# Graph attention on eight cores: another order of the five stores, and the four engines' instruction orders laid anew

**Profiler page.** How to read it: one execution, slowest core, us unless ns; L and a number is a source line. 1 busy time by engine, 2 the same in 40 slices (tenths; PEclk the granted TensorE clock), 3 DMA queues, 4 the chain that set the end, 5 groups by cost and what they waited for, 6 DMA issues and landing times.

```text
span 109.4 us, 2222 instructions; the slowest of 8 cores (108.9 to 109.4 us)
## 1 busy us (share of the span) xinstructions
PE 100.7 (92%) x718; PEld 91.0 (83%) x718; DVE 93.5 (85%) x269; ACT 73.9 (68%) x202; POOL 52.3 (48%) x56
## 2 busy tenths in 40 slices
PE   5989979999999999999999999999999999999600
PEld 2368858889997999999999999999999999999300
DVE  5769999979899999999897779999779779968940
ACT  2418478999899999895946974670745968775100
POOL 5226505198769700599974540012090440496920
PEclk9999999999999999999999999999999999999996
DMA  2899998200000000000000000000000000002065
GB/s 65 139 288 289 248 296 217 40 0 3 0 0 0 6 0 0 0 0 0 6 0 0 3 0 0 6 0 0 3 6 0 0 0 0 0 9 96 3 181 107
DMA packets 5536, 5.49 MB, mean 50 GB/s; under 512 B 900, under 2 KB 4868, under 8 KB 5524
## 3 DMA queue, kind: packets, MB, share of 16 engines
q1 hardware_dynamic: 5504, 5.31, 18.8%
q10 hardware_dynamic: 20, 0.03, 0.1%
HBM read 4.29 MB, written 1.05 MB: 49 GB/s over the span
## 4 chain that ended last, share of the span: by engine, by line
PE 85%; DMA 5%; DVE 3%; issue 1%; SPq 1%; DVEq 0%
PE bank L496 13%; PE bank L488 9%; PE bank L489 9%; PE bank L490 9%; PE bank L612 7%; PE bank L613 7%; PE bank L614 7%; DMA z<-in_L_gnn_W_heads_dram 5%; PE bank L644 3%; PE bank L582 3%; PE bank L563 3%; PE bank L683 3%; PE bank L691 2%; PE bank L523 2%; PE bank L538 2%; PE bank L545 1%
## 5 line engine op out<-in xcount | busy, mean ns | idle before, releaser
L1198 POOL TENSOR_TENSOR h_l<-elu_out,h_h 128x512 fp32r<-128x512 f32 x10 | 12.9, 1296 | 16.6 <-ACT h_h L826 13.9
L612 PE MATMUL bank<-wout_h,h_h 128*128 128x256 f32 x64 | 18.3, 286 | 0.0
L613 PE MATMUL bank<-wout_l,h_h 128*128 128x256 f32 x64 | 18.0, 281 | 0.0
L614 PE MATMUL bank<-wout_h,h_l 128*128 128x256 f32 x64 | 17.9, 280 | 0.0
L488 PE MATMUL bank<-g_h,wheads_h 128*128 128x256 f32 x48 | 13.9, 289 | 0.0
L490 PE MATMUL bank<-g_h,wheads_l 128*128 128x256 f32 x48 | 13.4, 280 | 0.0
L489 PE MATMUL bank<-g_l,wheads_h 128*128 128x256 f32 x48 | 13.4, 279 | 0.0
L1163 POOL TENSOR_TENSOR rstd<-ve,half_power 128x2 f32<-128x2 f32 (+1 forms) x10 | 6.9, 692 | 13.2 <-DVE ve L866 13.1
L738 ACT ACTIVATE z<-z,z_shift 128x128 f32<-128x128 f32 x32 | 12.5, 402 | 0.0
L998 DVE SCALAR_TENSOR_TENSOR elu_out<-elu_exp,bank 128x512 f32<-128x512 f32 x16 | 10.8, 681 | 1.6 <-ACT elu_exp L763 1.6
L612 PEld LDWEIGHTS bank<-wout_h,h_h 128*128 128x128 f32 x64 | 12.0, 188 | 0.2
(11 more groups left out here) (151 smaller groups left out, 303.6 us busy)
## 6 DMA issues: line engine op xcount, KB each, us to landing
z<-in_L_gnn_W_heads_dram SPq DMA_DIRECT2D x4, 256.0 KB, 5.6
elu_out<-in_L_gnn_W_out_dram SPq DMA_DIRECT2D x2, 512.0 KB, 9.1
x_in<-in_x_dram SPq DMA_DIRECT2D x3, 256.0 KB, 7.0
out_dram<-z SPq DMA_DIRECT2D x3, 256.0 KB, 3.4
w_f<-in_L_gnn_w_dram SPq DMA_DIRECT2D x2, 256.0 KB, 9.6
x_in<-in_x_dram SPq DMA_DIRECT2D x2, 128.0 KB, 2.4
ao_all<-in_L_gnn_a_out_dram SPq DMA_DIRECT2D x1, 256.0 KB, 11.0
out_dram<-z SPq DMA_DIRECT2D x2, 128.0 KB, 3.6
```

The costliest lines, as they stand in the source:

```text
L612: pe.matmul(psum, h1_h[:, p % 2, head, o, cols], wo_h[:, k, :], start=(k == 0), stop=False)
L613: pe.matmul(psum, h1_h[:, p % 2, head, o, cols], wo_l[:, k, :], start=False, stop=False)
L614: mm = pe.matmul(psum, h1_l[:, p % 2, head, o, cols], wo_h[:, k, :], start=False, stop=(k == KH - 1))
L1198: pool.tensor_tensor(place, value, high_part.bitcast(F32), ALU.subtract).then_inc(done["pool"], 1)
```

**Starting point.**

| | before |
|---|---|
| median of 3 (lowest to highest) | 111.24 us (110.88 to 111.33) |
| profiled execution's own time | 111.25 us |
| its span (slowest core, 6) | 109.4 us |
| PE / PEld busy | 100.7 / 91.0 us |
| DVE / ACT / POOL busy | 93.5 / 73.9 / 52.3 us |
| granted TensorE clock, mean of a core | 0.977 to 0.992 |
| HBM read, written | 4.29 MB, 1.05 MB |
| issue of a store on the sync queue (L450), min / median / max | 384 / 447 / 496 ns |
| first and last issue of a store begin | 98.9, 105.5 us |
| store, issue to landing, min / median / max | 2.3 / 3.5 / 3.8 us |
| Yi of a one-graph unit (L669, two matmuls) in the chain of waits | 0.22 us |
| chain that ended last, by engine | PE 85%, DMA 5%, DVE 3% |

**Reference program.**

```python
def _gat_heads(x, adj, W, a):            # x: [B,N,F], W: [H,F,O], a: [H,2O] -> [B,H,N,O]
    Wh = einsum('bnf,hfo->bhno', x, W)
    f1 = einsum('bhno,ho->bhn', Wh, a[:, :O]); f2 = einsum('bhno,ho->bhn', Wh, a[:, O:])
    e = f1[:, :, :, None] + f2[:, :, None, :]
    e = where(e > 0, e, 0.01 * e)
    e = where(adj[None, None] > 0, e, -1e9)
    return einsum('bhnm,bhmo->bhno', softmax(e), Wh)

h = relu(layernorm(x))                   # x: (64, 128, 256) f32, adj: (128, 128)
h = elu(_gat_heads(h, adj, W_heads, a_heads))       # 4 heads of 256
h = h.transpose(0, 2, 1, 3).reshape(B, N, 1024)
o = elu(_gat_heads(h, adj, W_out[None], a_out[None])[:, 0])
y = relu(o @ w1 + b1) @ w2 + b2 + o
out = x + layernorm(y) * ln_gamma + ln_beta
```

**Change tried.** The stores are issued in the order of units 0, 2, 1, 3, 4 in place of 0 to 4, each with the wait that it had. The order lists of the four engines are new: the steps are the same ones, and some have moved between engines (62 of them; of the last units' steps, `ob1`, `rl1` and `ob4` went from DVE to POOL, `Mae0`, `Mae1`, `Mbe0`, `rh0`, `P2e3` and `On4` from ACT to DVE, `Mbe1` from DVE to ACT). In TensorE's list the step `Yi4` stands ahead of `Ma4`, in DVE's `Ye3` ahead of `Yc4`, and in POOL's `Yg1` ahead of `Yp2`. Units, banks in number and the operations themselves are as before. The first lines of each list, and the lines around the tail:

```diff
+STORES = (0, 2, 1, 3, 4)
 ...
 PE_ORDER = """
-    warm0@0 ab0@0 hT0@1 ab1@2 ab2@3 Q2@4 Q3 hT1@5 Q0@6 ab3@7 Q1 Q4@1 Q5 Q6@0 F0@2 F1@3 hT2@5 S0@6 F2@7 S1@1 hT3@2 S2@5
+    warm0@0 ab0@0 hT0@1 ab1@2 ab2@3 Q2@4 Q3 ab3@5 Q0@6 hT1@7 Q1 Q4@1 Q5 Q6@0 F0@2 F1@3 hT2@7 S0@6 F2@5 S1@1 hT3@2 Q7
 ...
-    Yi0@2 Ma0@7 Nb5 Na6@1 Na7@3 R2@7 Nb6 Nb7 Mb1@0 P2_2@4 R3@7 Ma1@6 R4@5 Y0 O2@0 Yi1@7 P2_3@4 Y1 O3@6 P2_4@5 Ma2@1
-    Mb2@3 O4@4 Yi2@0 Y2 Mb3@2 Ma3@5 Mb4@1 Yi3@3 Y3 Ma4@6 Yi4@4 Y4
+    Ma0@4 O1@6 R2@5 Na6@2 Nb6 Na7@0 R3@1 Mb0@7 Nb7 Ma1@3 P2_2@5 Mb1@6 Yi0@4 R4@1 Y0 P2_3@7 O2@2 O3@3 Yi1@6 P2_4@1 Y1
+    Ma2@5 Mb2@0 Yi2@7 O4@2 Y2 Mb3@4 Ma3@5 Mb4@1 Yi3@3 Y3 Yi4@0 Ma4@2 Y4
 ACT_ORDER = """
 ...
-    We11 Wn12 Wh10 We12 Oe0 Nh2 Ru1 Re1 We13 Wn14 Wn15 We14 We15 Wh13 Oe1 Wh14 Mae0 Wh15 Nh4 Ru2 Nh5 fh1 Re2 Mbe0 rh0
-    Ru3 Re3 Mae1 Ru4 rh1 Re4 Nh6 On2 Nh7 Oe2 P2e3 Yn0 Oe3 P2e4 Mae2 Mbe2 On4 Oe4 Yn1 Mbe3 Mae3 Mbe4 Mae4
+    We11 P2e0 We12 Ru1 Re1 Wn13 On0 Oe0 We13 Nh3 Wn14 We14 Wh13 Wh14 P2e1 Wn15 Nh4 We15 Nh5 Wh15 Ru2 Oe1 Re2 Ru3 Re3
+    Mbe1 Ru4 rh1 Re4 On2 Oe2 Yn0 Oe3 Mae2 P2e4 Mbe2 Oe4 Yn1 Mbe3 Mae3 Mbe4 Mae4
 DVE_ORDER = """
 ...
-    On1 Ov1 Wv14 Nd5 oh1 Wv15 Wl14 ol1 Wl15 Rm2 Nd6 Rr2 Rp2 Nd7 Mbe1 P2e2 Rm3 Rr3 ob1 Rm4 rl1 Rp3 Yst0 Rr4 Rp4 Ov2
-    Ynb0 On3 ob2 Yst1 Ov3 Ynb1 Ov4 Yst2 ob4 Yc2 Yst3 Ye2 Yc3 Yst4 Yc4 Ye3 Ye4
+    Wv15 Wl13 On1 Wl15 Rm2 xb3 Ov1 Nd6 Rr2 oh1 Mae0 Mbe0 Rm3 Rp2 rh0 Nh6 Rr3 Nd7 Rp3 Mae1 Rm4 P2e2 Rr4 Nh7 P2e3 Rp4
+    Yst0 Ov2 Ynb0 ob2 On3 Yst1 Ov3 On4 Ynb1 Ov4 Yst2 Yc2 Yst3 Ye2 Yc3 Yst4 Ye3 Yc4 Ye4
 POOL_ORDER = """
-    LNp0 LNp1 whL0 whL1 LNp2 LNp3 LNp4 Sp0 woL0 Sp1 whL2 Sp2 Sp3 Hl2 whL3 Wl0 Wl1 Sp4 woL3 Wl3 Wl4 Sp6 Wl5 Sp7 Hl4 xb0
-    xb2 fl0 Wl6 Wl7 Wl8 Wl9 ob0 Wl13 xb4 fl1 rl0 Yp0 Yg0 Yp1 ob3 Yo0 Yp2 Yg1 Yp3 Yo1 Yp4
+    LNp0 LNp1 whL0 whL1 LNp2 LNp3 woL0 LNp4 Sp0 Sp1 woL1 Sp3 xb0 Hl2 woL2 whL2 Wl1 whL3 Hl3 Sp4 Wl2 woL3 xb1 Sp6 Wl4
+    Sp7 Wl5 Hl4 Wl8 fl0 Wl11 Wl12 Wl14 xb4 ob0 ol1 rl0 ob1 rl1 Yp0 Yg0 Yp1 ob3 Yo0 ob4 Yg1 Yp2 Yp3 Yo1 Yp4
 ...
-            for n, unit in enumerate(UNITS2):
+            for n in STORES:
                 if n < ALONE:
                     sp.wait_ge(y_done, n + 1)
                 else:
                     sp.wait_ge(y_last, n - ALONE + 1)
-                sp.dma_start(graphs(out_n, unit), y_of(unit)).then_inc(out_stored, 16)
+                sp.dma_start(graphs(out_n, UNITS2[n]), y_of(UNITS2[n])).then_inc(out_stored, 16)
             sp.wait_ge(out_stored, 16 * NU2)
```

More of the change, by code:

```diff
@@ L38 @@
 PE_ORDER = """
-    warm0@0 ab0@0 hT0@1 ab1@2 ab2@3 Q2@4 Q3 hT1@5 Q0@6 ab3@7 Q1 Q4@1 Q5 Q6@0 F0@2 F1@3 hT2@5 S0@6 F2@7 S1@1 hT3@2 S2@5
-    S3@6 hT4@3 Q7 F3@7 PT0@1 F4@2 S4@5 PT1@6 S5@3 W0@7 W1@1 PT2@6 W2@4 PT3@0 S6@5 W3@2 S7@6 G4@7 G5@0 G6@3 G7@1 Na0@7
-    Na1@5 W4@0 PT4@6 PT5@3 W5@1 W6@4 W7@2 G8@6 G9@3 Nb0 Nb1 G10@0 PT6@1 Na2@6 PT7@4 G11@3 Na3@1 G12@4 G13@0 R0@5 W8@3
-    W9@4 G14@5 W10@2 Nb2 G15@0 W11@3 Nb3 P2_0@4 W12@7 O0@5 W13@2 R1@0 Na4@4 W14@3 Na5@6 Nb4 P2_1@7 W15@0 Mb0@5 O1@1
-    Yi0@2 Ma0@7 Nb5 Na6@1 Na7@3 R2@7 Nb6 Nb7 Mb1@0 P2_2@4 R3@7 Ma1@6 R4@5 Y0 O2@0 Yi1@7 P2_3@4 Y1 O3@6 P2_4@5 Ma2@1
@@ L44 @@
-    Mb2@3 O4@4 Yi2@0 Y2 Mb3@2 Ma3@5 Mb4@1 Yi3@3 Y3 Ma4@6 Yi4@4 Y4
+    warm0@0 ab0@0 hT0@1 ab1@2 ab2@3 Q2@4 Q3 ab3@5 Q0@6 hT1@7 Q1 Q4@1 Q5 Q6@0 F0@2 F1@3 hT2@7 S0@6 F2@5 S1@1 hT3@2 Q7
+    S2@7 hT4@3 S3@6 F3@5 F4@1 PT0@7 S4@2 PT1@3 S5@6 W0@5 W1@7 PT2@3 S6@0 PT3@1 W2@4 S7@2 W3@5 G4@3 G5@1 G6@6 G7@7
+    Na0@0 Na1@3 W4@1 W5@6 PT4@7 W6@4 PT5@2 W7@7 PT6@5 Nb0 G8@1 G9@2 Nb1 PT7@6 Na2@5 G10@1 G11@2 G12@4 G13@0 G14@6 R0@1
+    W8@2 W9@7 Nb2 G15@1 W10@4 W11@0 Na3@6 P2_0@2 Nb3 W12@3 R1@7 W13@5 Na4@1 O0@4 Nb4 W14@2 Na5@7 P2_1@0 W15@3 Nb5
@@ L45 @@
+    Ma0@4 O1@6 R2@5 Na6@2 Nb6 Na7@0 R3@1 Mb0@7 Nb7 Ma1@3 P2_2@5 Mb1@6 Yi0@4 R4@1 Y0 P2_3@7 O2@2 O3@3 Yi1@6 P2_4@1 Y1
+    Ma2@5 Mb2@0 Yi2@7 O4@2 Y2 Mb3@4 Ma3@5 Mb4@1 Yi3@3 Y3 Yi4@0 Ma4@2 Y4
 """.split()
 ACT_ORDER = """
-    aH0 hTe0 whH0 whH1 whH2 whH3 hTe1 Qe0 Qe2 LNr2 Fh0 woH1 Fh1 hTe2 Su0 LNr3 Fh2 Se0 Su1 Su2 Su3 Se1 Fh3 Se2 Fh4 Se3
-    Hh2 Su4 PTe2 Wn1 We0 PTe3 We1 Se4 Su5 Wh1 Gh5 Su6 Hh3 Gh7 Su7 Se5 Wn2 Wn3 We2 We3 PTe4 Wh2 PTe5 Se6 We4 Wn5 Wh3
-    We5 Wh4 Wn6 We6 Se7 Gh9 Gh10 Wn7 PTe7 fh0 We7 Wh6 Gh11 Gh13 Ru0 Wn9 We8 We9 Re0 Wh8 Nh0 Wn10 Wh9 We10 Gh15 Wn11
@@ L50 @@
-    We11 Wn12 Wh10 We12 Oe0 Nh2 Ru1 Re1 We13 Wn14 Wn15 We14 We15 Wh13 Oe1 Wh14 Mae0 Wh15 Nh4 Ru2 Nh5 fh1 Re2 Mbe0 rh0
-    Ru3 Re3 Mae1 Ru4 rh1 Re4 Nh6 On2 Nh7 Oe2 P2e3 Yn0 Oe3 P2e4 Mae2 Mbe2 On4 Oe4 Yn1 Mbe3 Mae3 Mbe4 Mae4
+    aH0 hTe0 whH0 whH1 hTe1 Qe0 whH2 Qe2 LNr2 Fh0 Fh1 hTe2 LNr3 Su0 Fh2 Su1 Se0 Su2 Se1 Fh3 Su3 Se2 Se3 Fh4 Qe3 Wn0
+    We0 Su4 Wn1 PTe3 whH3 Su5 We1 Wn2 Wh0 Gh4 We2 Su6 Gh5 Gh6 Gh7 Se4 Se5 Su7 Se6 PTe4 Wn4 We3 We4 PTe5 Wn5 Se7 We5
+    Wn6 PTe6 Gh8 Wh5 PTe7 We6 Wn7 Nh0 Gh11 We7 Gh12 Wh6 Gh13 Ru0 Gh14 Wn9 We8 Re0 We9 Wn10 Gh15 We10 Wh8 Wh10 Wn11
@@ L52 @@
+    We11 P2e0 We12 Ru1 Re1 Wn13 On0 Oe0 We13 Nh3 Wn14 We14 Wh13 Wh14 P2e1 Wn15 Nh4 We15 Nh5 Wh15 Ru2 Oe1 Re2 Ru3 Re3
+    Mbe1 Ru4 rh1 Re4 On2 Oe2 Yn0 Oe3 Mae2 P2e4 Mbe2 Oe4 Yn1 Mbe3 Mae3 Mbe4 Mae4
 """.split()
 DVE_ORDER = """
-    LNs0 LNr0 aL0 LNs1 wa0 LNr1 wa1 wa2 wa3 wa4 wa5 LNs2 wa6 wa7 LNb2 waS0 MK0 LNs3 Fl0 LNs4 LNb3 woH0 Fl1 Sm0 LNb4
-    woH2 Fl2 LNr4 hTe3 Sr0 Sm1 Sm2 hTe4 Sr1 Fl3 Sm3 PTe0 PTe1 Sr2 Qe1 Qe3 woH3 Sr3 Fl4 Wn0 PTl2 Sm4 Wv0 PTl3 woL1 Wh0
-    Wv1 Gh4 Sr4 Gl4 Gl5 Gh6 Sm5 Gl6 Gl7 woL2 Sr5 Sp5 Sm6 Wv2 Hl3 Wv3 Hh4 Wn4 PTl4 PTl5 Wl2 Sr6 Sm7 Wv4 Wv5 Gh8 Wh5 Gl8
@@ L57 @@
-    Wv6 Sr7 Nd0 Gl9 PTe6 PTl6 Nd1 PTl7 Gl10 Nh1 Gl11 Gh12 Gl12 Wv7 Gl13 Rm0 Wh7 Wn8 Wv8 Gh14 Rr0 Wv9 Gl14 Wv10 Rp0
-    Gl15 xb1 P2e0 Nd2 Nd3 Wv11 xb3 On0 Wl10 Wv12 Wh11 Rm1 Wl11 Wn13 Ov0 Wh12 Rr1 Nh3 Rp1 Wv13 oh0 ol0 Nd4 P2e1 Wl12
-    On1 Ov1 Wv14 Nd5 oh1 Wv15 Wl14 ol1 Wl15 Rm2 Nd6 Rr2 Rp2 Nd7 Mbe1 P2e2 Rm3 Rr3 ob1 Rm4 rl1 Rp3 Yst0 Rr4 Rp4 Ov2
-    Ynb0 On3 ob2 Yst1 Ov3 Ynb1 Ov4 Yst2 ob4 Yc2 Yst3 Ye2 Yc3 Yst4 Yc4 Ye3 Ye4
+    LNs0 aL0 LNr0 LNs1 wa0 wa1 LNr1 wa2 wa3 wa4 wa5 LNs2 wa6 wa7 LNb2 waS0 LNs3 MK0 Fl0 woH0 LNb3 Fl1 LNs4 woH1 Sm0
@@ new lines @@
+    LNb4 Fl2 LNr4 Sm1 hTe3 Sr0 hTe4 Sm2 Hh2 Sr1 Fl3 Sm3 PTe0 PTe1 Hh3 Sr2 Sp2 Sr3 woH2 Fl4 Qe1 PTe2 Wv0 PTl2 PTl3 Sm4
+    Sm5 Wv1 Wh1 Wl0 Wn3 Gl4 Gl5 Gl6 Gl7 Wv2 Sr4 Wh2 Sm6 woH3 Sm7 Sr5 Sp5 Sr6 PTl4 Wv3 Wv4 Wh3 Wl3 PTl5 Wh4 Sr7 Hh4 Wv5
+    PTl6 Gl8 Nd0 Gh9 Gl9 Wv6 PTl7 Gh10 Nd1 Gl10 Gl11 Wv7 Gl12 Gl13 Wh7 Wl6 Wl7 xb2 Wn8 fh0 Gl14 Wv8 Rm0 Nd2 Rr0 Nh1
+    Wv9 Nh2 Rp0 Gl15 fh1 Wv10 Wh9 Nd3 Wl9 Wn12 Wl10 Wv11 Rm1 Wh11 Rr1 Wv12 Wh12 Rp1 Ov0 Wv13 oh0 fl1 Nd4 ol0 Wv14 Nd5
+    Wv15 Wl13 On1 Wl15 Rm2 xb3 Ov1 Nd6 Rr2 oh1 Mae0 Mbe0 Rm3 Rp2 rh0 Nh6 Rr3 Nd7 Rp3 Mae1 Rm4 P2e2 Rr4 Nh7 P2e3 Rp4
```

**Estimate beforehand.** The prediction took TensorE to bound the kernel up to its last matmuls and the stores to set the end. From 111.24 us, less 1.35 for the stores, plus 0.3 of losses, it forecast 110.2 us, range 109.5 to 111.4.

**Outcome.** Run time went down by 0.55%.

| | before | after |
|---|---|---|
| median of 12 (lowest to highest) | 111.35 us (110.88 to 111.83) | 110.52 us (110.18 to 111.54) |
| profiled execution's own time, span | 111.25, 109.4 us | 110.51, 108.7 us |
| PE / DVE / ACT / POOL busy | 100.7 / 93.5 / 73.9 / 52.3 us | 101.2 / 94.0 / 71.3 / 56.7 us |

The ratio is 0.9945, 95% interval 0.9926 to 0.9964: the change makes the kernel faster by about 0.6%. The lines of the new kernel have numbers that are one higher (L451 is the store, L1062 is VectorE's last step, L1186 GpSimd's).

What follows compares the result with a forecast made beforehand.

Steps and rivals of the forecast that it cites:

- The stores give 1.35 us: Tail: with unit 2 stored before unit 1, unit 4's store lands at 107.75 in place of 109.1, 1.35 us gained.
- TensorE's body can't become shorter, only longer: Up to the last matmuls: TensorE is busy every microsecond from 30 to 60 us, with the same work in the new order.
- The matmuls of Yi4 (a transpose) ahead of those of Ma4 (the first product of the last unit's MLP) cost 0.2 us: Tail: the last ReLU and Y4's matmuls start about 0.2 us later, with DVE waiting closely; 0.2 us taken back.
- the sum: Whole kernel: 111.24 us, less 1.35 for the stores, plus 0.3 for the later matmuls and small gaps, makes 110.2 us.
- 0.1 us for small new gaps: No place named: an allowance of 0.1 us lost to small new gaps.
- The way to the other side: At 30 to 40 us: late reordered copies stall TensorE by 1.8 us, making 112.0 us; slower by over 0.5% had chance 0.14.

**Why the prediction was right, and where it was not.**

The main cause of the outcome is the order of the stores. Before, unit 2 was ready 1.25 us ahead of unit 1 (102.74 and 103.99 us in the slowest core) but was stored behind it, so 768 KB were written in one block at the end, and the last store landed 3.99 us after the last result (the mean of eight cores). With the stores reordered and nothing else changed the kernel took 109.89 us against 111.18, ratio 0.9888, and that tail was 2.78 us. The new orders of the engines, with the old order of stores, made it slower: 111.58 us against the same 111.18, ratio 1.0040. Together they give the measured 110.52 us, ratio 0.9945, against a prediction of 110.2 (range 109.5 to 111.4).

Point by point:

- *The stores give 1.35 us.* Right in mechanism and nearly in size: with the stores alone the tail behind the last result shrank by 1.20 us, and the ratio 0.9888 of 111.18 us is 1.25. The prediction let the last store land 2.6 us after it began; with the stores alone it took 2.86 us in the slowest core and 2.4 to 2.9 in the eight.
- *TensorE's body can't become shorter, only longer.* Right: from the first matmul that leaves the loading phase to the MLP of unit 2 it was 82.00 us before, and never under 81.8 in any core of any kernel here.
- *The matmuls of Yi4 (a transpose) ahead of those of Ma4 (the first product of the last unit's MLP) cost 0.2 us.* The stretch from unit 2's last product (Y2) to unit 4's (Y4) is longer by 0.22 us, 5.50 in place of 5.28, and 5.28 us again when the two are put back. But it did not reach the end in the way that the sum had it. Three steps of the new orders lose time: this one, a collision of two engines at 80 us and a longer power in the tail, told in the next two points. With only the collision removed the kernel took 109.82 us, and with all three removed 109.78; the last result came 0.45 us later in the first of these, and its store landed no later. The stores ahead were still draining, and took the delay up.
- *0.1 us for small new gaps.* This is the term that was mis-sized. In five of eight cores TensorE lost 0.6 us at 80 us, and the slowest core of the profiled execution, which sets the time, is one of the five. The change moved the subtraction Wl13 from GpSimd to VectorE, and it and GpSimd's addition ob0 now begin within 20 ns of one another; one of the two is blocked and takes 1.58 us in place of 0.68 (Wl13) or 1.04 (ob0). With ob0 one place later in GpSimd's list the 0.6 us was gone from all eight cores, and the time was 109.82 us, ratio 0.9892 in place of 0.9945. That is 0.6 us in place of 0.1. The whole sum was too low by only 0.3 us because the errors partly offset one another, the 0.2 us of the point above among them, which the sum had and which did not reach the end; so much of its closeness is luck.
- *A step of the tail that the prediction left out.* The change puts VectorE's Ye3 (two SBUF operands) ahead of Yc4 (one of them in PSUM). GpSimd's last power (the root of the last norm) then runs beside Ye3 and takes 0.77 us in place of 0.56, and the last result comes 0.23 us later. Put back, it was 0.56 again, in every core.
- *The way to the other side: a late copy stalls TensorE where VectorE and ScalarE are nearly full, from 30 to 40 us.* That did not happen: TensorE was busy for 10.00 of those 10 us in the slowest core. The stall came at 80 us, where VectorE had just been idle for 1.95 us, up to 78.77 in the slowest core, and from a step that was not late but slow. Room on an engine's busy share says nothing on whether its next instruction will be held up by a neighbour.

The collision is one that the Trainium skill describes, in the page "SBUF — State Buffer", section "Who interferes with whom": such a pair contends, and the order of issue decides which of them is blocked. The runs agree where the starts are clearly apart: GpSimd 42 ns ahead, VectorE took 1.55 us; VectorE 44 ns ahead, GpSimd took 1.54. In the 32 traced cores of the four kernels that have this pair, the one ahead kept its length in all 13 where the starts are 12 ns or more apart. Closer than that the recorded starts don't tell: in 7 of 19 the one that began ahead was blocked, by up to 11 ns.

**What to carry to other kernels.**

Order the stores by when their data is ready, not by their number, above all the last few: here one swap was worth 1.1% and put 256 KB less in the final block. When steps are moved between VectorE and GpSimd, look for pairs that begin together and both read SBUF (a VectorE instruction with two SBUF operands beside a GpSimd step with an SBUF input), and set them apart in the order lists, or let the one that TensorE waits for begin first by a clear margin. Change the order of stores and the order of work in separate steps: the gain of one here hid that the other cost 0.4% with the old order of stores and 0.6% with the new one (ratios 0.9945 and 0.9888).

**What the runs showed of the hardware.**

- Two engines' instructions that began within 50 ns of one another decided over 0.6 us of TensorE time, one way in some cores and the other way in the rest, in one execution: VectorE lost in five cores of eight after the change, in four with the old order of stores, in five with the matmuls of Ma4 put back ahead and in five with VectorE's Yc4 put back ahead. Starts under 12 ns apart don't say which one loses.
- The loser shows no idle time ahead of it. Its record begins at once and is longer (1.58 us in place of 0.68), so it looks like a slow instruction and not like a wait. Only the neighbour's row beside it tells.
- It holds for a small GpSimd operation too: a power of 128x1 elements took 0.77 us beside a VectorE step with two SBUF operands and 0.56 beside one with a PSUM operand.
- From its beginning to its landing a store of the slowest core took 1.9 to 2.8 us after the change, and 3.4 to 3.8 us before it in the four stores of the final block. The rate of that block of 768 KB fell from 340 to about 205 GB/s in its second half. Why it fell is not shown.
- One late load cost 1.3 us in one core of one traced execution: VectorE idled for 1.41 us at 18 us until `W_out` was there, and TensorE waited in turn.
